# Products stored unnormalised; reciprocals taken once and multiplied in by GpSimd

## The diff under test

Attention stores products and sums as they are. ScalarE copies both out of the side bank at the start of the next unit, the sums go to a tensor `sums_s` in memory. In the last batch the sums of seven batches are loaded, VectorE takes all their reciprocals in one instruction, and they are stored as `recip_s`; those of the last batch follow in the feed-forward part. There each tile's reciprocals are loaded, each row spread over the 32 partitions of its head by four transfers, and GpSimd multiplies them in between its ratios and values of y. The low context parts of later batches are all made by GpSimd; in g = 1 GpSimd sums two heads and VectorE two. The quantiser's magnitudes are written over their source instead of into a buffer of their own.

```diff
+def load_recips(sp, recip_s, att_r, rows, r_in):
+
+    by_place = recip_s.rearrange("(c j) q -> j c q", j=HG)
+    for j in range(HG):
+        src = by_place[j, :, bass.ds(rows, P)]
+        sp.dma_start(att_r[j * DK:(j + 1) * DK, :, :], src[None, :, :].to_broadcast((DK, KC, P))
+                     ).then_inc(r_in, 16)
+
+
+def scale_att(nc, pool, t, att_lo, att_r, att_in, r_in, att_scaled):
+
+    pool.wait_ge(att_in, t * 16 + 16)
+    pool.wait_ge(r_in, t * (16 * HG) + 16 * HG)
+    nc.gpsimd.tensor_tensor(att_r[:, :, :], att_lo[:, :, :].bitcast(F32), att_r[:, :, :], ALU.mult
+                            ).then_inc(att_scaled, 1)
...
+        POOL_HEADS, DVE_HEADS = (HG, 2, 3, 3), (0, 2, 1, 1)
...
+                    if g == 1:
+
+                        for k in range(2):
+                            sp.wait_ge(att_stored[k], 64 * (B - 1))
+                        sp.dma_start(recips[:, :], sums_s[:, 0:EARLY_SUMS].rearrange(
+                            "h (s q) -> h s q", s=HEAD_ROWS)).then_inc(sums_in, 16)
+                    elif g == 2:
+                        sp.wait_ge(recips_ready, 1)
+                        sp.dma_start(recip_s[:, 0:EARLY_SUMS].rearrange(
+                            "h (s q) -> h s q", s=HEAD_ROWS), recips[:, :]).then_inc(recips_stored, 16)
+                    else:
+                        sp.wait_ge(recips_stored, 16)
+                        load_recips(sp, recip_s, att_r, 0, r_in)
...
-                sp.dma_start(att_s[g * P:(g + 1) * P, bass.ds(bb, SQ)], att[:, g % 2, :]
+                sp.dma_start(att_s[g * P:(g + 1) * P, bass.ds(bb, SQ)], att[:, g % 2, 0:SQ]
+                             ).then_inc(att_stored[g % 2], 16)
+                sp.dma_start(sums_s[g * HG:(g + 1) * HG, bass.ds(bb, SQ)], att[0:P:DK, g % 2, SQ:2 * SQ]
                              ).then_inc(att_stored[g % 2], 16)
...
-                for c in (0, 2):
+                for c in (0, 2) if isinstance(b, int) and b == 0 else range(KC):
...
-                    for h in range(HG - 1):
+                    for h in range(POOL_HEADS[g]):
                         full_sums(b, g, h)
+                if last:
+                    scale_att(nc, pool, 0, att_lo, att_r, att_in, r_in, att_scaled)
...
+            def take_products(before, g, b_stored, bank):
+
+                act.wait_ge(pv_done, before + 1)
+
+                wait(act, att_stored[g % 2], b_stored * 64 + 32 * (g // 2))
+                nc.scalar.activation(att[:, g % 2, :], side_banks[bank][:, 0:2 * SQ], ACT.Copy
+                                     ).then_inc(att_ready, 1)
...
+                    if g > 0:
+                        take_products(b * G + (g - 1), g - 1, b, products_bank(g - 1, last))
+                    elif not isinstance(b, int) or b > 0:
+                        take_products(b * G - 1, G - 1, b - 1, products_bank(G - 1, False))
...
-            def normalise(before, g, b_stored, bank):
-
-                dve.wait_ge(pv_done, before + 1)
-
-                wait(dve, att_ready, before)
-                nc.vector.reciprocal(rsum[:, :], side_banks[bank][:, SQ:2 * SQ]).then_inc(rsum_ready, 1)
-                dve.wait_ge(rsum_ready, before + 1)
-
-                wait(dve, att_stored[g % 2], b_stored * 32 + 16 * (g // 2))
-                nc.vector.tensor_tensor(att[:, g % 2, :], side_banks[bank][:, 0:SQ], rsum[:, :], ALU.mult
-                                        ).then_inc(att_ready, 1)
...
-                    if last and g == G - 1:
-                        normalise(b * G + (g - 1), g - 1, b, products_bank(g - 1, last))
+                    if last and g == 2:
+
+                        dve.wait_ge(sums_in, 16)
+                        nc.vector.reciprocal(recips[:, :], recips[:, :]).then_inc(recips_ready, 1)
                     for op, *at in plan:
-                        if op == "max" and 2 * at[0] + at[1] == NORM_AT[g]:
-                            if g > 0:
-                                normalise(b * G + (g - 1), g - 1, b, products_bank(g - 1, last))
-                            elif not isinstance(b, int) or b > 0:
-                                normalise(b * G - 1, G - 1, b - 1, products_bank(G - 1, False))
...
+                        elif op == "head" and POOL_HEADS[g] <= at[0] < HG - 1:
+                            for part in range(2):
+                                head_sums(b, g, at[0], part)
...
-                    if g == 0 and not last:
-                        split_ctx(b + 1)
...
+                load_recips(sp, recip_s, att_r, rows, r_in)
...
+                if has_next(i):
+                    scale_att(nc, pool, i + 3, att_lo, att_r, att_in, r_in, att_scaled)
+                if has_o(i):
                     quant.values(pool, y_item(i), 1, y[:, :], D)
...
-                act.wait_ge(att_in, t * 16 + 16)
+                act.wait_ge(att_scaled, t + 1)
                 for c in range(KC):
-                    nc.scalar.activation(att_hi[:, c, :], att_lo[:, c, :].bitcast(F32), ACT.Identity,
+                    nc.scalar.activation(att_hi[:, c, :], att_r[:, c, :], ACT.Identity,
...
+                if number(i) and i == -1:
+                    dve.wait_ge(last_sums_in, 16)
+                    nc.vector.reciprocal(last_recips[:, :], last_recips[:, :]).then_inc(last_recips_ready, 1)
```

More of the change, by code:

```diff
@@ L40 @@
 NT = B * SQ // P
+HEAD_ROWS = P // H
+EARLY_SUMS = (B - 1) * SQ
 SLICES = ((0, 512), (512, 512), (1024, 384))
@@ L130, in ratios, with magnitudes, codes @@
                                      ).then_inc(self.ratio_ready, 1)
-    def magnitudes(self, act, n, width):
+    def magnitudes(self, act, n, mag, width):
         wait(act, self.ratio_ready, n + 1)
-        self.nc.scalar.activation(self.mag[:, 0:width], self.code[:, 0:width], ACT.Abs, scale=STEP
+        self.nc.scalar.activation(mag[:, 0:width], self.code[:, 0:width], ACT.Abs, scale=STEP
                                   ).then_inc(self.mag_ready, 1)
-    def codes(self, dve, n, width):
-        code, mag = self.code[:, 0:width], self.mag[:, 0:width]
+    def codes(self, dve, n, mag, width):
+        code, mag = self.code[:, 0:width], mag[:, 0:width]
         wait(dve, self.mag_ready, n + 1)
@@ L155, in values, with make_identity @@
                                          ).then_inc(self.value_ready, 1)
-def make_identity(pool, identity, ready):
+def make_identity(pool, identity, ready, before=0):
     pool.memset(identity[:, :], 0.0).then_inc(ready, 1)
-    pool.wait_ge(ready, 1)
+    pool.wait_ge(ready, before + 1)
     pool.affine_select(out=identity[:, :], in_=identity[:, :], compare_op=ALU.not_equal, fill=1.0,
@@ L315, in _ @@
                 if b == 3:
-                    quant.magnitudes(act, 0, 512)
+                    quant.magnitudes(act, 0, wt[:, :], 512)
         @block.vector
@@ L380, in _ @@
                 if b == 4:
-                    quant.codes(dve, 0, 512)
+                    quant.codes(dve, 0, wt[:, :], 512)
         @block.tensor
@@ L422 @@
 EARLY_AT = (1, 3, 5)
-NORM_AT = (3, 4, 4, 4)
 def has_early(g, last):
@@ L477, in attend @@
 def attend(nc, ctxT, bk, q_s, w_items, w_s, att_s, wk_hi, wk_lo, wv_hi, wv_lo, kstack, qstack,
-           ctx_raw, woT, early_w, wo_raw, wo_loaded, ffw_loaded, bv, att_lo, bv_sb, att_in, bv_loaded):
+           ctx_raw, woT, early_w, wo_raw, wo_loaded, ffw_loaded, bv, att_lo, bv_sb, att_in, bv_loaded,
+           sums_s, recip_s, att_r, r_in, att_scaled):
     with ExitStack() as ctx:
@@ L504, in attend @@
         mrow = sb("mrow", [4 * HG, QT], F32R)
-        rsum = sb("rsum", [P, SQ])
-        att = sb("att", [P, 2, SQ])
+        att = sb("att", [P, 2, 2 * SQ])
+        recips = sb("recips", [P, EARLY_SUMS // HEAD_ROWS])
         wt = sb("wt1", [P, W_BATCH, 512])
@@ L529, in attend @@
         tile_done, max_ready = sem("tile_done"), sem("max_ready")
-        neg_hi_ready, neg_ready, zeros_ready = sem("neg_hi_ready"), sem("neg_ready"), sem("zeros_ready")
+        neg_hi_ready, neg_ready = sem("neg_hi_ready"), sem("neg_ready")
         mT_done, mrow_ready = sem("mT_done"), sem("mrow_ready")
         scores_done, probs_ready, sums_ready = sem("scores_done"), sem("probs_ready"), sem("sums_ready")
[L533 to L536, removed]
+        pool_added, dve_added = sem("pool_added"), sem("dve_added")
+        dve_sums_ready = sem("dve_sums_ready")
+        pv_done, att_ready = sem("pv_done"), sem("att_ready")
+        sums_in, recips_ready, recips_stored = sem("sums_in"), sem("recips_ready"), sem("recips_stored")
         att_stored = [sem("att_stored0"), sem("att_stored1")]
@@ L565, in sums_count, with ctx_lo_count, dve_sums_count @@
         def sums_count(b, g, h):
[L567 to L572, removed]
+            return b * sum(POOL_HEADS) + (sum(POOL_HEADS[:g]) + h + 1)
+        def ctx_lo_count(b, c):
+            return b * KC + (c + 1) - KC // 2
+        def dve_sums_count(b, g, h):
+            return b * sum(DVE_HEADS) + (sum(DVE_HEADS[:g + 1]) - HG + h + 1)
```

(86 more changed lines are left out.)

45 lines of the change are left out of this document (22 added, 23 removed).

## What the kernel has to compute

```python
def proj(x, w, b):
    y = x @ w.T + b
    return y.reshape(B, -1, HEAD, D_K).transpose(0, 2, 1, 3)
qh, kh, vh = (proj(q, wq, bq), proj(k, wk, bk), proj(v, wv, bv))
scores = jnp.einsum('bhqd,bhkd->bhqk', qh, kh) / jnp.sqrt(jnp.float32(D_K))
probs = jax.nn.softmax(scores, axis=-1)
ctx = jnp.einsum('bhqk,bhkd->bhqd', probs, vh)
concat = ctx.transpose(0, 2, 1, 3).reshape(B, S, D_MODEL)
return concat @ wo.T + bo
...
gate = fp4_linear(x, w_gate)
y = fp4_linear(x, w_up)
h = jax.nn.silu(gate) * y
return fp4_linear(h, w_down)
...
x = x + xattn(_layernorm(x), ctx_1024, ctx_1024, ...)
x = x + ffn(_layernorm(x), ...)
```

## The kernel as it stood

| what | us |
|---|---|
| median of 3 runs | 1200.46 (1200.12 to 1202.37) |
| profiled execution, its own time | 1199.07 |
| its span | 1197.0 |
| TensorE busy in the span | 1073.8 (90%) |
| VectorE busy | 862.2 (72%) |
| ScalarE busy | 499.0 (42%) |
| GpSimd busy | 516.6 (43%) |
| TensorE busy from 80 to 760 us (attention) | 613.3 |
| TensorE busy from 760 to 1197 us (feed-forward) | 401.7 |
| mean granted TensorE clock, share of full speed | 0.962 |

### One profiled run, no edit

The page is one execution under the profiler, slowest core; times in us unless marked ns, Lnnn a source line. Parts: engine busy times, 40 slices in busy tenths (PEclk is TensorE's granted clock), DMA queues, the critical chain, the costliest instruction groups (busy, mean ns, idle before and its releaser), DMA issues. The chain is left out here.

```text
span 1197.0 us, 20865 instructions
## 1 busy us (share of the span) xinstructions
PE 1073.8 (90%) x7004; PEld 876.0 (73%) x7004; DVE 862.2 (72%) x1284; ACT 499.0 (42%) x932; POOL 516.6 (43%) x431
## 2 busy tenths in 40 slices
PE   6978899899899899899898999758999999999997
PEld 5876677677677677677776776446788888888885
DVE  7946688688787787787787787678765665666643
ACT  4433444543454444445534444444433333433321
POOL 4012555654664565546545556613332223233321
PEclk9988899999999999899999999869999999999998
DMA  8565254253353453453552434451111111112000
GB/s 273 177 192 151 72 141 127 73 162 106 83 155 100 106 155 91 130 131 96 146 152 71 129 96 108 168 202 41 57 45 45 44 44 44 53 53 70 28 18 26
DMA packets 84315, 124.45 MB, mean 104 GB/s; under 512 B 12336, under 2 KB 44080, under 8 KB 84272
## 3 DMA queue, kind: packets, MB, share of 16 engines
q1 hardware_dynamic: 84272, 123.88, 35.8%
HBM read 59.74 MB, written 27.00 MB: 72 GB/s over the span
## 5 line engine op out<-in xcount | busy, mean ns | idle before, releaser
L807 ACT ACTIVATE probs<-score_bank 125x448 f32<-125x448 f32 x384 | 203.4, 541 | 236.4 <-PE score_bank L1003 232.1
L860 DVE TENSOR_REDUCE mx<-max_banks 112x1 f32<-112x752 f32 x256 | 235.9, 935 | 68.4 <-PE max_banks L982 67.6
L1003 PE MATMUL score_bank<-qstack,kstack 98*125 98x224 f32 x768 | 155.4, 291 | 1.8 <-ACT probs L807 1.3
L982 PE MATMUL max_banks<-kstack,qstack 96*112 96x376 f32 x512 | 147.2, 370 | 7.1 <-DVE mx L860 4.1
L1003 PEld LDWEIGHTS score_bank<-qstack,kstack 98*125 98x125 f32 x768 | 135.5, 195 | 20.0 <-ACT probs L807 7.1
L76 PE MATMUL gu_banks<-w_hi,yT_hi 128*128 128x512 f32 (+1 forms) x336 | 126.5, 377 | 3.0 <-DVE raw_buf L1450 3.0
L732 POOL TENSOR_TENSOR half_sum<-probs 125x448 f32<-125x448 f32 x72 | 84.9, 1179 | 101.5 <-ACT probs L807 101.5
L78 PE MATMUL gu_banks<-w_hi,yT_lo 128*128 128x512 f32 (+1 forms) x336 | 125.4, 373 | 0.0
L982 PEld LDWEIGHTS max_banks<-kstack,qstack 96*112 96x112 f32 x512 | 77.8, 182 | 55.2 <-issue 39.8
L1120 PE MATMUL side_bank<-probs,v_sb 125*32 125x224 f32 x1536 | 99.3, 365 | 10.1 <-ACT v_sb L831 10.0
L736 POOL TENSOR_TENSOR half_sum<-half_sum,probs 125x448 f32<-125x448 f32 x72 | 83.7, 1163 | 47.1 <-ACT probs L807 41.1
(11 more groups left out here) (129 smaller groups left out, 2423.9 us busy)
## 6 DMA issues: line engine op xcount, KB each, us to landing
kstack<-kT_hi SPq DMA_DIRECT2D x256, 93.8 KB, 2.2
raw_buf<-ctxT SPq DMA_DIRECT2D x8, 1500.0 KB, 7.1
kstack<-kT_lo SPq DMA_DIRECT2D x128, 93.8 KB, 2.2
qstack<-q_s SPq DMA_DIRECT2D x96, 112.0 KB, 2.3
w_s<-w_T SPq DMA_DIRECT2D x33, 256.0 KB, 2.1
wt<-w_items SPq DMA_DIRECT2D x8, 1024.0 KB, 5.6
early_w<-w_s SPq DMA_DIRECT2D x4, 1024.0 KB, 7.2
late_lo<-w_s SPq DMA_DIRECT2D x5, 768.0 KB, 7.2
```

What stands on the lines that cost most here:

```text
L807: nc.scalar.activation(probs[:, h, 2 * cp * SQ:2 * (cp + 1) * SQ], score_banks[(HALF * h + cp) % 2][0:CH, 0:2 * SQ], ACT.Exp, scale=SCORE_ ...
L860: nc.vector.reduce_max(mx[:, 2 * h + t:2 * h + t + 1], max_banks[0:QT, t, :, 0:KH], AX.XY).then_inc(max_ready, 1)
L982: last = nc.tensor.matmul(max_banks[0:QT, t, s, 0:KH], qstack[0:96, g, h, t * QT:(t + 1) * QT], kstack[0:96, g, h, k0:k0 + KH], start=True ...
L1003: last = nc.tensor.matmul(score_banks[(HALF * h + cp) % 2][0:CH, k * SQ:(k + 1) * SQ], kstack[0:STACK, g, h, c * CH:(c + 1) * CH], qstack[ ...
```

## Measured

Run time went down by 4.4%.

The kernel with the change takes 1148.28 us (median of 4 runs, 1144.71 to 1149.95), the kernel before 1200.29 us in the same comparison (1200.0 to 1202.37): a ratio of 0.9559, 95% interval 0.9533 to 0.9585. The profiled execution of the kernel after has a span of 1147.2 us (before 1197.0), TensorE busy 1057.7 us (before 1073.8), with a mean granted clock of 0.976 (before 0.962).

What follows compares the result with a forecast made beforehand. TensorE was taken to bound attention, busy nearly all the time and otherwise mostly waiting for buffers, above all the product bank. Sum: 1200.5 - 40 + 4 + 4 = 1168.5 us; predicted 1169 us, 8 times in 10 between 1154 and 1186 us.

Steps and rivals of the forecast that it cites:

- The main cause: Attention: TensorE waits 39.5 and 7.1 us for the product bank, which VectorE holds for its reciprocal; a ScalarE copy frees it.
- I expect about 40 of the 46.6 us of these waits to go: Attention, TensorE's waits for `att`: bank free at about 0.6 us instead of after 2 us and a maximum; 40 us less.
- The rest to stay as shorter waits for maxima: Attention: what is left of the 46.6 us after about 40 go stays as TensorE's shorter waits for VectorE's maxima.
- The second head on VectorE, 4 us: Attention, one unit of four: three more VectorE adds, at most 0.93 us each; of at most 8 x 2.8 us, 4 added.
- GpSimd stands idle, so nothing: Attention: two more context parts per batch on GpSimd add nothing, since it stands idle 101 us before its sums.
- The feed-forward part, 4 us: First feed-forward tiles, where TensorE waits for `att_lo`: GpSimd's 1.06 us multiply and later landing add 4 us in all.

## Looking back

### Why the prediction fell short

**The main cause was named, and mis-sized.** The prediction said that TensorE waits for the product bank, which VectorE holds until reciprocal and multiply are done, and that a ScalarE copy would free it. Both waits, 39.5 and 7.1 us, are gone, and with them 13.1 us that TensorE spent at a lower clock behind them. Three more kernels show that the freed bank carries the 52 us, and not the sums and context parts that moved too. With the context parts put back on VectorE alone, the kernel still took 1148.5 us, the time of the full change; with the second head put back on GpSimd alone it took 1145.9 us. With context parts and sums moved and the bank still freed by VectorE it took 1177.2 us. Both put back at once was not run. Nor was a kernel in which VectorE itself copies the bank out, so how much is due to the short copy and how much to ScalarE's shorter queue stays open.

**The step that failed: "I expect about 40 of the 46.6 us of these waits to go".** As a count of idle time it was near: 46.6 us went and about 9 us came back as other waits. What failed is that it took a wait to be worth at most its length, and put the clock behind the wait at nothing. In g = 1, the second of the four units of a batch, the wait of 3.88 us was followed by 4.1 us at a granted clock of 0.59, in which a matmul of 376 columns took 0.52 us instead of 0.34. TensorE was busy 17.38 us there before and 15.59 us after, for the same work. Seven such stretches are 13.1 us that no row of waits shows, since TensorE counts as busy in them. That the idle stretch is the cause was shown by filling the waits of the kernel before with useless matmuls, without shortening them. With both the wait in g = 1 and the one in g = 2 filled, the kernel took 1189.7 us instead of 1200.1, and every stretch of g = 1, 2 and 3 in seven batches was at full clock. With only the one in g = 1 filled it took 1196.7 us, since the clock then fell behind the other wait in five of seven batches. The Trainium skill ("TensorE: Matmul & The Clock Gate", section "HAM oscillation — how this bites in real kernels") tells of waits that recur in a loop and make each next burst of matmuls start at the low clock; by that rule, the trace agrees for the wait of 3.9 us, behind which the clock fell in all of seven batches, with an engine's wait in the place of the page's DMA wait.

**What the prediction had not looked for.** It described the bank as held by a reciprocal that stands among the maxima. In g = 1, 3.49 us of context parts stood in front of it on VectorE, which is why that wait was 3.9 us long where in g = 2 it was 1.8; with these parts moved to GpSimd no wait for `att` was over 1.8 us. The timeline of one unit would have shown both this and the slow matmuls.

**"The rest to stay as shorter waits for maxima" was right.** The wait for maxima rose from 4.1 to 11.4 us. Most of the rise is in the stretch g = 2, 1.1 us in each batch: where a wait of 1.78 us was taken away, the stretch became only 0.6 us shorter.

**The second head on VectorE, 4 us, was right in size.** The prediction counted 4 us for a second head of sums that VectorE adds in g = 1. With it back on GpSimd the stretch g = 2 took 15.58 us instead of 16.14, 4 us over seven batches, though the medians of the two kernels differ by 2.4 us only and their intervals overlap. The reason given, three adds of at most 0.93 us, was not the whole: beside GpSimd's own adds, one took 1.56 us.

**"GpSimd stands idle, so nothing" for the context parts was wrong, though small.** GpSimd had the time, but it then ran beside VectorE's adds and made them longer: g = 2 took 16.14 us with the context parts on GpSimd and 14.76 us with half of them on VectorE, against 1.0 us more in g = 1.

**The feed-forward part, 4 us, cost 2.1 us.** The windows from the last row of maxima to the end, before:

```profile
757.58:1197.00 439.42, 403.98 (x1984) 340.27 (x1978) 278.01 (x444) 157.00 (x251) 137.24 (x86) 0.95 0.18 58
```

and after:

```profile
705.69:1147.20 441.51, 403.37 (x1984) 339.88 (x1976) 281.07 (x441) 158.10 (x253) 157.34 (x100) 0.95 0.21 67
```

439.4 us against 441.5. The multiply of the attention output by its reciprocals took 1.52 us in the mean, not the 1.06 us of the prediction, and yet the part grew by 2.1 us only, against the 21.2 us that all 14 take, so most of them are hidden between ratios and values. The prediction put its 4 us on the first tiles, where TensorE waits for `att_lo`; that wait became shorter, 10.3 to 9.1 us. Longer became the waits for GpSimd's values of y (9.3 to 10.4 us), for `hT_lo` (0.9 to 3.5) and for the product of gate and up projection (3.0 to 3.8); why was not tried.

**The sum as it was:** 46.6 us of waits gone, 13.1 us of slow clock gone, about 9 us of new waits (maxima 7.3 more, the matmul that turns the negated maxima 1.7 more: 3.3 against 1.6), 2.1 us lost behind: 48.6 us, against 49.8 us between the spans. Beside the forecast: waits less the second head, 40 - 4 = 36 us, measured 37.6; clock 0, measured 13.1; feed-forward part 4 us lost, measured 2.1. The clock is the largest part of the miss.

### What to carry to other kernels

When a wait of TensorE recurs, look at the matmuls right behind it: the same shape at two durations, or a granted clock under 1.00 in a window on those few us, can be time that the wait costs and that neither the wait's row nor the busy share shows (here 1.8 us behind each wait of 3.9 us). When an engine holds a PSUM bank, see what stands in front of the release in its order; a plain copy by an engine with idle time frees the bank without that queue. Before work goes to an idle GpSimd, see which VectorE instructions it will then run beside.

### What the runs showed of the hardware

A wait of 1.78 us in g = 2 left the clock at 1.00 in six of seven batches of the kernel before, but with the wait of g = 1 filled by matmuls it was followed by 4 us at 0.62 to 0.68 in five of seven. So how long an idle stretch TensorE may have is not a fixed number in this kernel; what else decides it was not tried.

VectorE was slower beside GpSimd: an add of 125x448 in SBUF from 0.62 to 1.56 us, a subtraction of 112x8 from 0.17 to 1.03 us. GpSimd's context part took 2.14 us in the median in the kernel before, where VectorE made parts of its own in the same stretch, and 1.80 us in the kernel after, where only the first two were VectorE's. The Trainium skill ("GPSIMD Engine Reference", section "Specifications") says that the two share their SBUF interfaces and contend where a VectorE instruction has two SBUF inputs; the trace agrees for these. VectorE's maxima, which read PSUM, took 0.935 us in both kernels.
